# Dense rows of nine tiles on 40 slots, slot-major counts in PSUM, three rows to a batch

## What was changed

The dense edges are held in rows of nine tiles (1152 edges, WE) in place of groups of four, and a row's window has 40 slots (SL) in place of 20. There are 69 such rows (BATCHES 23 x BW 3), three to a batch; 3 x 40 = 120 columns of `counts`, as before. The edges left for gathering are 248 groups of 512 (253 before). The nine tiles have 9, 9, 8, 8, 7, 6, 7, 9 and 9 slots and begin at slots 0, 3, 8, 11, 16, 21, 24, 27 and 31.

A row is built as two "builds" (its left and its right side), so there are 23 x 3 x 6 = 414 builds. Each fills two banks of ten slots (PC), so a row fills four. The bank is now laid out slot by slot: slot w's 49 blocks (HB, 50 before) stand side by side, so a tile's matmul writes one unbroken run. A tile that reaches over a bank's edge is done by one matmul for each bank. ScalarE's cast reads the bank across (stride 49) and writes it in the old order. The middle tile belongs to both sides and has buffers of its own (`jmid`, `lmid`).

```
-BATCHES = 25
-BG = 6
+BATCHES = 23
+BW = 3
+BG = 2 * BW
+WT = 9
+WE = WT * P
+D_OFF = (0, 3, 8, 11, 16, 21, 24, 27, 31)
+D_WID = (9, 9, 8, 8, 7, 6, 7, 9, 9)
+MT = 4
+SL = 40
+PC = 10
+OWN = ((0, 1, 2, 3), (5, 6, 7, 8))
-HB = 50
+HB = 49
...
             def count(i):
                 pe.wait_ge(dhot_ok, i + 1)
-                for half in range(2):
-                    m = 2 * i + half
+                for part in range(2):
+                    m = 2 * i + part
                     if m >= 3:
                         pe.wait_ge(d_count, m - 2)
-                    to = psB[m % 3][:, 0:HH * WG].rearrange("p (h w) -> p h w", w=WG)
-                    for u in range(TPG):
-                        a = JAT[u] + half * HH * WID[u]
-                        t = pe.matmul(to[:, :, OFF[u]:OFF[u] + WID[u]], lhot[:, i % HOTS, u, 0:P],
-                                      jhot[:, i % HOTS, a:a + HH * WID[u]],
-                                      start=(u == 0), stop=(u == TPG - 1), skip_group_check=True)
+                    low = (2 * (i % 2) + part) * PC
+                    tiles = [u for u in range(WT) if D_OFF[u] < low + PC and D_OFF[u] + D_WID[u] > low]
+                    to = psB[m % 3]
+                    for u in tiles:
+                        a, z = max(D_OFF[u], low), min(D_OFF[u] + D_WID[u], low + PC)
+                        rows_hot, cols_hot = hots(i, u)
+                        t = pe.matmul(to[:, HB * (a - low):HB * (z - low)], rows_hot,
+                                      cols_hot[:, HB * (a - D_OFF[u]):HB * (z - D_OFF[u])],
+                                      start=(u == tiles[0]), stop=(u == tiles[-1]), skip_group_check=True)
                     t.then_inc(d_build, 1)
...
-                    act.copy(counts[q % 2][:, half * HH:(half + 1) * HH, k * WG:(k + 1) * WG],
-                             psB[m % 3][:, 0:HH * WG].rearrange("p (h w) -> p h w", w=WG)).then_inc(d_count, 1)
+                    act.copy(counts[q % 2][:, :, a:a + PC],
+                             psB[m % 3][:, 0:HB * PC].rearrange("p (w h) -> p h w", w=PC)).then_inc(d_count, 1)
...
             def dense_hot(i):
                 q, k = divmod(i, BG)
                 t, b = divmod(q, BATCHES)
-                g = b * BG + k
+                w, side = b * BW + k // 2, k % 2
                 if i >= HOTS:
                     dve.wait_ge(d_build, 2 * (i - HOTS + 1))
-                for u in range(TPG):
-                    w = WID[u]
-                    dve.tensor_scalar(jhot[:, i % HOTS, JAT[u]:JAT[u] + HB * w], iota_j[w][:, :],
-                                      float(t * HB * w), jkey[:, g, u:u + 1], ALU.add, ALU.is_equal)
-                dve.tensor_tensor(lhot[:, i % HOTS, :, :], (iota_l[:, :] if i < 2 else iota_n).unsqueeze(1).to_broadcast([P, TPG, P]),
-                                  lkey[:, g, :].unsqueeze(2).to_broadcast([P, TPG, P]), ALU.is_equal).then_inc(dhot_ok, 1)
+
+                def column_hot(to, u):
+                    dve.tensor_scalar(to, iota_j[:, 0:HB * D_WID[u]], float(t * JT), jkey[:, w, u:u + 1],
+                                      ALU.add, ALU.is_equal)
+
+                numbers = iota_l[:, :] if i < 2 else iota_n
+                for u in OWN[side]:
+                    column_hot(jhot[:, i % HOTS, JAT[u]:JAT[u] + HB * D_WID[u]], u)
+                if side == 0:
+                    column_hot(jmid[:, i // 2 % 2, :], MT)
+                    dve.tensor_tensor(lmid[:, i // 2 % 2, :], numbers, lkey[:, w, MT:MT + 1].to_broadcast([P, P]),
+                                      ALU.is_equal)
+                u = OWN[side][0]
+                full = [P, len(OWN[side]), P]
+                dve.tensor_tensor(lhot[:, i % HOTS, :, :], numbers.unsqueeze(1).to_broadcast(full),
+                                  lkey[:, w, u:u + len(OWN[side])].unsqueeze(2).to_broadcast(full),
+                                  ALU.is_equal).then_inc(dhot_ok, 1)
...
-                for k in range(BG):
-                    add_to(acc[:, t, at_col(dense_cols[k])], psQ[q % 2][:, 3 * D + k * WG:3 * D + (k + 1) * WG],
-                           ADD_D[q] - BG + k + 1)
+                for k in range(BW):
+                    add_to(acc[:, t, at_col(dense_cols[k], SL)], psQ[q % 2][:, 3 * D + k * SL:3 * D + (k + 1) * SL],
+                           ADD_D[q] - BW + k + 1)
```

More of the change, by code:

```diff
@@ L108, in touches, with wide_touches @@
         return SLOPE * g - SLACK - MID <= (i + 1) * P - 1 and SLOPE * g + AHEAD + WG > i * P
+    def wide_touches(w, i):
+        first = SLOPE * (GD + w * WE / GE)
+        return first - SLACK - D_MID <= (i + 1) * P - 1 and first + AHEAD + SL > i * P
     def plan(hand):
@@ L196, in build @@
         e_key = prep(mem, 0)
[L197 to L203, removed]
+        e_jlo = mem[:, EW:EW + 2 * WE].rearrange("p (a j) -> p a j", a=2)
+        e_hi = mem[:, EW + 2 * WE:EW + 3 * WE].bitcast(I32)
+        spare = mem[:, EW + 3 * WE:]
+        AB = HB * BW * SL
+        JW = HB * max(sum(D_WID[u] for u in own) for own in OWN)
+        JAT = {u: HB * sum(D_WID[v] for v in own if v < u) for own in OWN for u in own}
         JB = max(AB, NB * D)
@@ L597, in turn, with turn_wide @@
                     t = pe.transpose(psE[m % 2][:, u * P:(u + 1) * P], cols(u), ident[:, :])
+                t.then_inc(turn_t, 1)
+            def turn_wide(m, a, tiles):
+                pe.wait_ge(*set_sem(m - 2))
+                for n, u in enumerate(tiles):
+                    t = pe.transpose(psE[m % 2][:, n * NW:(n + 1) * NW], e_jlo[0:NW, a, u * P:(u + 1) * P],
+                                     ident[0:NW, 0:NW])
                 t.then_inc(turn_t, 1)
@@ L630, in _ @@
                             pe.wait_ge(key_ok, 1)
-                        turn(m, TPG, lambda u: e_key[:, m - KEY, part(u)])
+                        turn(m, TPG, lambda u: near(e_key)[:, m - KEY, part(u)])
                     else:
@@ L635, in _ @@
                         b, a = divmod(m - PAIR, 2)
[L636 removed]
+                        turn_wide(m, a, PAIRS[b])
             pe.wait_ge(ok_all, 1)
@@ L1009, in _ @@
                 dve.scalar_tensor_tensor(out=parts(e_rel, u), in0=parts(e_dst, u), scalar=float(OFF[u]),
-                                         in1=lo[:, :].unsqueeze(2).to_broadcast([P, GB, P]),
+                                         in1=level(lo).to_broadcast([P, SB_, P]),
                                          op0=ALU.subtract, op1=ALU.subtract)
-            link(dve.tensor_tensor(e_key, e_dst, bound[:, :].unsqueeze(2).to_broadcast([P, GB, GE]), ALU.is_ge))
+            for u in range(WT):
+                dve.scalar_tensor_tensor(out=tile(e_rel, u), in0=tile(e_dst, u), scalar=float(D_OFF[u]),
+                                         in1=lo[:, SB_:GB].to_broadcast([P, P]), op0=ALU.subtract, op1=ALU.subtract)
+            dve.tensor_tensor(near(e_key), near(e_dst), level(bound).to_broadcast([P, SB_, GE]), ALU.is_ge)
+            link(dve.tensor_tensor(far(e_key), far(e_dst), bound[:, SB_:GB].to_broadcast([P, WE]), ALU.is_ge))
             dve.sem_inc(edge_done, 1)
@@ L1015, in _ @@
             for u in range(TPG):
-                m = dve.scalar_tensor_tensor(out=parts(e_ok, u), in0=parts(e_rel, u), scalar=float(WID[u]),
-                                             in1=parts(e_ok, u), op0=ALU.is_lt, op1=ALU.mult)
+                dve.scalar_tensor_tensor(out=parts(e_ok, u), in0=parts(e_rel, u), scalar=float(WID[u]),
+                                         in1=parts(e_ok, u), op0=ALU.is_lt, op1=ALU.mult)
+            for u in range(WT):
+                m = dve.scalar_tensor_tensor(out=tile(e_ok, u), in0=tile(e_rel, u), scalar=float(D_WID[u]),
+                                             in1=tile(e_ok, u), op0=ALU.is_lt, op1=ALU.mult)
```

215 lines of the change are left out of this document (121 added, 94 removed).

## The program it belongs to

```
h   = relu(layernorm(x))
agg = [relu(h)]
for t in 0..2:
    msg = relu(h[src] @ W_e[t].T + b_e[t])          # one row of 128 per edge
    msg = where(edge_type == t, msg, 0)
    agg.append(segment_sum(msg, dst, N))            # [N, 128]
upd = agg(concatenated, 512 wide) @ W_n[node_type].T + b_n[node_type]
out = x + upd + h
```

## Baseline

| | us |
|---|---|
| median of 3 runs | 1460.96 (1460.74 to 1462.85) |
| profiled execution, its own time | 1458.84 |
| its span, first to last instruction | 1456.6 |
| TensorE busy | 1417.5 (97%) |
| VectorE busy | 1086.0 (75%) |
| ScalarE busy | 565.4 (39%) |
| GpSimd busy | 1003.6 (69%) |
| mean granted TensorE clock | 0.987 |

### One profiled run, no edit

The page is one execution under the profiler, slowest core; times in us unless marked ns, Lnnn a source line. Parts: engine busy times, 40 slices in busy tenths (PEclk is TensorE's granted clock), DMA queues, the critical chain, the costliest instruction groups (busy, mean ns, idle before and its releaser), DMA issues.

```text
span 1456.6 us, 29052 instructions
## 1 busy us (share of the span) xinstructions
PE 1417.5 (97%) x10079; PEld 1180.2 (81%) x10079; DVE 1086.0 (75%) x3644; ACT 565.4 (39%) x1099; POOL 1003.6 (69%) x1065
## 2 busy tenths in 40 slices
PE   7969999999999999999999999999999999999997
PEld 3447888888888888888888888888888888888874
DVE  5888887877887778878777878777766777677632
ACT  5755444344444334434434434334323333323310
POOL 2347777777777777777777777777777777777760
PEclk9989999999999999999999999999999999999998
DMA  8562322322332262323222322432222222222220
GB/s 280 181 190 73 85 77 71 90 76 65 89 90 78 57 200 69 89 68 88 67 72 75 85 70 75 132 108 57 58 66 63 68 62 61 58 73 62 62 54 25
DMA packets 95629, 126.32 MB, mean 87 GB/s; under 512 B 21135, under 2 KB 72838, under 8 KB 95484
## 3 DMA queue, kind: packets, MB, share of 16 engines
q0 software_dynamic: 32384, 66.39, 18.0%
q1 hardware_dynamic: 62222, 57.05, 12.2%
q10 hardware_dynamic: 878, 1.02, 0.2%
HBM read 98.69 MB, written 25.68 MB: 85 GB/s over the span
## 4 chain that ended last, share of the span: by engine, by line
PE 92%; DVE 4%; issue 1%; DMA 1%; ACT 1%; POOL 0%; DVEq 0%; SPq 0%; ACTq 0%; POOLq 0%
PE ps L684 41%; PE ps L668 25%; PE ps L654 14%; PE ps L703 7%; PE ps L701 3%; PE ps L591 1%; PE ps L700 1%; DMA message_table<-work 1%; PE ps L691 1%; DVE arena L1059 1%; DVE work L1150 0%; DVE lhot L1061 0%; PE ps L589 0%; DMA work<-message_table 0%; DVE acc L1125 0%
## 5 line engine op out<-in xcount | busy, mean ns | idle before, releaser
L531 POOL DMA_INDIRECT rows<-message_table,idx x1012 | 980.1, 968 | 359.6 <-issue 279.0
L829 ACT CAST arena<-ps 128x500 f16<-128x500 f32 x900 | 473.9, 579 | 779.1 <-PE ps L668 768.9
L684 PE MATMUL ps<-mem,arena 128*120 128x384 bf16 x3675 | 681.1, 328 | 1.5 <-DVE mem L1155 1.5
L684 PEld LDWEIGHTS ps<-mem,arena 128*120 128x120 f16 x3675 | 480.2, 135 | 90.1 <-issue 4.4
L1059 DVE TENSOR_SCALAR arena<-iota_j,jkey 128x400 bf16<-128x400 f16 (+2 forms) x1800 | 492.4, 334 | 79.8 <-PE ps L668 77.6
L668 PE MATMUL ps<-arena,lhot 128*128 128x200 bf16 (+2 forms) x3600 | 441.0, 272 | 10.4 <-DVE lhot L1061 6.7
L668 PEld LDWEIGHTS ps<-arena,lhot 128*128 128x128 bf16 x3600 | 353.8, 105 | 56.3 <-DVE lhot L1061 7.9
L1125 DVE TENSOR_TENSOR acc<-ps,acc 128x20 f32 (+1 forms) x703 | 134.2, 191 | 239.8 <-PE ps L654 154.0
L1061 DVE TENSOR_TENSOR lhot<-ps,lkey 128x512 bf16<-128x512 f32 x448 | 303.4, 677 | 0.0
L654 PEld LDWEIGHTS ps<-onehot,rows 128*128 128x128 f32 x2024 | 254.5, 194 | 10.8 <-issue 6.5
L654 PE MATMUL ps<-onehot,rows 128*128 128x27 f32 x2024 | 249.0, 263 | 5.6 <-DVE acc L1125 5.6
(11 more groups left out here) (107 smaller groups left out, 330.5 us busy)
## 6 DMA issues: line engine op xcount, KB each, us to landing
rows<-message_table,idx POOLq DMA_INDIRECT x1012
message_table<-work SPq DMA_DIRECT2D x49, 192.0 KB, 2.0
work<-message_table SPq DMA_DIRECT2D x21, 448.0 KB, 4.4
kept_planes<-work SPq DMA_DIRECT2D x14, 672.0 KB, 3.2
mem<-kept_planes SPq DMA_DIRECT2D x14, 672.0 KB, 4.7
own_hT<-work SPq DMA_DIRECT2D x49, 64.0 KB, 1.7
work<-own_hT SPq DMA_DIRECT2D x49, 64.0 KB
xr<-in_x_dram SPq DMA_DIRECT2D x48, 64.0 KB, 2.1
```

What stands on the lines that cost most here:

```text
L531: pool.indirect_dma_start(out=rows[:, g % SLOTS, u, :], out_offset=None, in_=table_rows, in_offset=bass.IndirectOffsetOnAxis(ap=idx[:, g, ...
L684: m = pe.matmul(psQ[q % 2][0:BG * WG, 0:3 * D], counts[q % 2][:, c * MC + e, :], planes[:, c * MC + e, :, :].rearrange("p v d -> p (v d)") ...
L829: act.copy(counts[q % 2][:, half * HH:(half + 1) * HH, k * WG:(k + 1) * WG], psB[m % 3][:, 0:HH * WG].rearrange("p (h w) -> p h w", w=WG)) ...
```

## Expected

TensorE bounds before; 96 us off it would end at 1360.6, but GpSimd's gathers take over: last start 1352, rows at 1355, then block, add and tail give span 1371, median 1375 us, range 1361 to 1411.

## On the chip

Change in run time: -5.3%.

| | before | after |
|---|---|---|
| median of 4 runs, us | 1460.85 | **1381.7** (1379.95 to 1388.58) |
| profiled execution / its span | 1458.84 / 1456.6 | 1379.95 / 1378.1 |
| ratio | | 0.9467, 95% interval 0.9431 to 0.9503 |

Forecast: 1375 us, span 1371, range 1361 to 1411. The change takes 79 us off, the forecast said 86, and the bound moved from TensorE to GpSimd.

What follows compares the result with a forecast made beforehand.

Steps and rivals of the forecast that it cites:

- TensorE's sum: TensorE's savings in products, gathered groups, transposes and counts: 96 us, so by itself it would end at 1360.6.
- products: TensorE's product matmuls: 75 batches of 49 become 69 of 49, 294 fewer at 0.163 us, -48 us.
- counts: TensorE's count matmuls: 207 rows at 1.53 us in place of 450 builds at 0.80, -43 us, bounds -47 and +3.
- rival 1: TensorE stays the bound because each weight load and matmul pair has a floor: end 1407, middle case 1382, chance 0.24.
- 25 broken runs: Reason given for count matmuls at 2.0 columns a nanosecond against 2.36: broken writes to PSUM, 10 to 25 ns a matmul.
- GpSimd's sum: 992 gathers at 1.274 us from 89.1, last start 1352; rows at 1355, then block, add and three finishes: span 1371.
- stage 1: Preparation before the gathers: 36 more small instructions, some 5 us on VectorE, covered by an earlier start, costed at nothing.
- the case without cover: Preparation if VectorE's earlier start, after the twelfth block's loads, does not hide the added work: +5 us.
- The odd one-hots: VectorE's one-hots of odd length or odd start: taken as no cost, upper bound +300 us.
- rival 3: VectorE loses its fast rate on odd runs: +300 us of work, span priced at 1520, chance 0.09.
- The cast across: ScalarE's 828 casts of 490 elements reading PSUM with a stride: taken at 0.57 us as now, upper bound 1.14.
- rival 4: ScalarE's cast doubles in time, partly absorbed by three banks: up to +40 us, about 1400, chance 0.06.

Runs made afterwards that it cites:

- e1: The changed kernel with three gathers for each group in place of four, a quarter of the gathered messages left out: span 1358.4 us, median 1359.2.
- e2: The kernel before with the same cut, three gathers for four: span 1456.6 us, median 1458.3, ratio to before 0.997.
- e3: The kernel before with each count matmul writing one unbroken run in place of 25 short ones, counts in wrong places: span 1409.2 us.
- e5: The kernel before with four equal count matmuls, each 25 runs of 8 at even words of the bank, counts wrong: span 1405.6 us.
- e7: The changed kernel with 24 batches in place of 23, so 72 dense rows and 241 gathered groups: median 1444.2 us, span 1444.0.
- e9: The changed kernel run again unchanged on another chip, for comparisons there: median 1381.85 us, ratio to before 0.9459.
- e11: The changed kernel with edge loads cut into 112 + 8 and 64 + 4 rows in place of 120 and 68: 1380.54 us, ratio 0.9441.
- e12: The changed kernel with ScalarE's cast reading the bank straight on in place of at stride 49, counts in wrong order: median 1388.4 us.
- e10: The changed kernel with 24 batches and edge loads cut into 112 + 1 and 64 + 7 rows: median 1390.9 us, span 1392.5.

## Review

### Why the prediction was right

**The bound moved where it was said to.** The decisive step was to price a gather at 0.968 + 0.306 = 1.274 us and not by its busy share of 69%. Measured after: (1353.3 - 91.4)/991 = 1.273. e1 and e2 show it from both sides.

**TensorE's sum.** Forecast 96 us, so 1360.6 alone; e1 gives 1358.4. That the two lie so close is luck in part. e1's first gather came 4.6 us later than before, and from there to its end it is 1264.7 us against 1367.5: 103 saved, not 96. By the distances between starts, products gave 50 (48 forecast), counts 44 (43), gathered groups 4 (4) and the finishes 4 that were forecast at nothing. A row's counts took 1.52 us, where 1.53 was taken and 1.51 was the lower bound. e3 and e5 show that the difference is a price of how the counts are written, against rival 1's floor: spacing follows the columns down to 27 ns for 49 of them. The step was right in its sum and too coarse in its reason: "25 broken runs" should have been "runs that cut a pair of words". (Rival 1's 1416 is off by its own terms: a floor of 107 ns under each of the 14 pairs makes a row 1.83 us and the end 1422.)

**GpSimd's sum.** The last gather was forecast at 1352 and came at 1353.3. The span was 7 us over 1371, in terms that are small each:
- stage 1, costed at nothing: the first gather at 91.4 and not 89.1, +2.3; the gathers' rate, 1.273 for 1.274, took 0.6 of it back. Over the profiles of the new geometry (without e7) the first gather came at 91.4, 92.0, 92.9, 93.7, 95.7, 96.8, 97.0 and 100.1, over those of the old at 89.1, 89.2, 89.4, 89.6 and 91.6. That is some 5 us on the mean, what the prediction gave for the case without cover. It is also most of what the profiled runs of the changed kernel differ by: from the first gather to the end it is 1286.7 us in it, 1285.5 in e9 and 1286.8 in e11. The cover itself did not come: VectorE was to start earlier, and started at 40.8 for 40.3. But the late ones have something else in common. Of the table's 98 matmuls with the edge weights (L616, L591 before), 8 to 16 ran slowly (over 0.7 us each, the others 0.48 or 0.60) in the profiles that began gathering by 93.7, and 26 to 30 in those that began at 95.7 or later; in the old geometry 4 to 7, and 16 in the one that began at 91.6. In e9 the granted clock is 0.81 over 35 to 60 us, in e12 0.59, in the kernel before 1.00; e10's rows read 1.00 there although 30 of its matmuls are as slow. At 16 slow ones the two geometries lie 0.4 us apart (92.0 and 91.6). The two go together over 13 profiles; no run set the one and read the other.
- from the last gather's start to the last block 5.1 us and not 3: +2.1. I had the block wait for its rows; it waited for TensorE, busy with the finish in front of it at half rate. From the block's start to the next finish 2.96 us passed and not 1.4, +1.6: the block took 1.39 at the lower clock, and the add with what stood around it 1.57. The three finishes took 16.7 us and not 15.2, +1.5, the first of them at the lower clock. The prediction had the 2.2 us of one slow finish as its upper end and took the lower one.

**What was costed at nothing.** The odd one-hots: right, 0.24 us (rival 3 falls). The Trainium skill's page "VectorE: DVE Perf Modes" (Mode 2×_1P) asks for 4-byte starts for the packed mode; here the 441 elements from an odd one show no price, as the Trainium skill's page "Vector Engine (DVE) Microarchitecture Reference" (5.1) has it. The cast across: right, 573 ns (rival 4 falls). VectorE altogether: 1066.4 for 1086.0, 20 lighter where 14 were forecast.

**What stays open.** Why stage 1 has more slow matmuls in the new geometry. The rule of the Trainium skill (DMA: Bandwidth & Descriptors, cited above) gives its load of 68 rows four DMA engines, but e11, which mends this, can't be told from e9. And why a cut pair costs 0.55, 0.47 and 0.38 ns in three patterns was not followed further.

### What to carry to other kernels

Price the second engine by the distance between its instructions, not by its busy share: GpSimd at 69% had 3% of slack, and it decided what 96 us off TensorE were worth. When writing TensorE's output in short runs, put each on an even word with an even length: here such runs were free, and so was turning the order in ScalarE's cast out of PSUM. Look too at what stands in front of the last item of the bound's chain: a finish there cost as much as it saved behind. After any change of a tile's row count, look at the outer dimension of every load: a prime cost 55 us in a part that nobody had touched.

### What the runs showed of the hardware that I had not expected

- Eight matmuls of 200 columns in 25 runs of 8 take 0.69 us at even words of PSUM and 0.84 at odd ones; 1600 columns unbroken take 0.69. Runs of 2 and of 6 words at distance 10, from an even word on, are as free.
- A bf16 pair of a 128-column weight load and a 49-column matmul takes 27 ns in a stream, one of 98 columns 43.
- For this cast, reading PSUM at a stride of 49 words costs ScalarE nothing: 573 ns for 490 elements both ways.
- Loads of 113 and 71 rows in place of 112 + 1 and 64 + 7 cut the DMA rate of stage 1 from 193 to 87 GB/s and made the kernel 53 us longer (1444.2 against 1390.9).
- TensorE's busy share stayed at 96% while GpSimd bounded and e1 took 20 us off.
